# Attention scores from the query and key tensors in place, in four row groups of TensorE, in place of stacked copies

## The edit

The scores read the high and low parts where ScalarE and VectorE leave them: head group g lies in partitions 32g to 32g+31 of `q_hi`, `q_lo`, `k_hi` and `k_lo`, now tensors of their own. A round takes the four head groups, one to each group of 32 rows, each into its own bank, and three products are accumulated. The maxima are written into a matrix that is zero outside of each head's place (`row_of`); transposed and negated it is `shift`, a block-diagonal operand, and a fourth product with ones adds it to the transposed scores. The stacks, their transfers and the transfers of the maxima's row are gone. The units' order is by round: the first eight units of scores are now query block 0, the last eight block 1, and the exponentials 4 and 5 come behind the copies of the mask (`spread`).

```diff
@@ _unit_order
-    u += [("A", "maxT", 0), ("F", "ssq", 0), ("F", "normT", 0)]
+    u += [("A", "maxT", 0), ("F", "ssq", 0), ("A", "maxT", 1), ("F", "normT", 0)]
     u += [("A", "st", n) for n in range(4)]
-    u += [("F", "maskT", 0)] + [("A", "st", n) for n in range(4, 6)]
-    u += [("F", "spread", v) for v in range(4)] + [("A", "st", n) for n in range(6, 12)]
+    u += [("F", "maskT", 0)]
+    u += [("F", "spread", v) for v in range(4)] + [("A", "st", n) for n in range(4, 12)]
@@ tensors
-        q_stack = sb("q_stack", [HEADS, SEQ], F32R)
-        k_stack = sb("k_stack", [KV, SEQ], F32R)
-        maxima = sb("maxima", [TILES * HEADS])
-        minus_max = sb("minus_max", [P])
+        q_hi, q_lo = (sb(f"q_{k}", [CHUNKS, SEQ], F32R) for k in ("hi", "lo"))
+        k_hi, k_lo = (sb(f"k_{k}", [SEQ], F32R) for k in ("hi", "lo"))
+        maxima = sb("maxima", [TILES, GROUP, P])
+        shift = sb("shift", [TILES, GROUP, P], F32R)
+        ones_r = sb("ones_r", [P], F32R)
-        q_hi, q_lo = vecs[:, 0:CHUNKS, :], vecs[:, CHUNKS:ROUTES, :]
-        k_hi, k_lo = roped[:, 0, 0:SEQ], roped[:, 0, SEQ:2 * SEQ]
@@ transfers
-        def stack_queries(eng, g):
-
-            for part, qs in enumerate((q_hi, q_lo, q_hi)):
-                eng.dma_start(q_stack[part * HD:(part + 1) * HD, g * GROUP:(g + 1) * GROUP, :].bitcast(F32),
-                              qs[g * HD:(g + 1) * HD]).then_inc(S[f"stacked{g}"], 16)
-
-        def stack_keys(eng, g, name):
-            for part, ks in enumerate((k_hi, k_hi, k_lo)):
-                eng.dma_start(k_stack[part * HD:(part + 1) * HD, g, :].bitcast(F32),
-                              ks[g * HD:(g + 1) * HD]).then_inc(S[name], 16)
@@ which head and block a unit is
-            g, t, pair = u // 4, u // 2 % 2, u % 2
+            g, t, pair = u % 4, u // 8, u // 4 % 2
             return (GROUP * g + 2 * pair, GROUP * g + 2 * pair + 1), t
+        def row_of(h):
+
+            return h // GROUP * HD + h % GROUP
+
         def tile_of(u):
-            return (u, 0, 0) if u < KV else ((u - KV) // 2, 1 - (u - KV) % 2, 1)
+            return u % KV, int(KV <= u < 2 * KV), int(u >= KV)
@@ SyncE
-                    wait(sp, "minus_ready", i)
-                    for t in range(TILES):
-                        sp.dma_start(q_stack[SHIFT_ROW:SHIFT_ROW + 1, :, t * P:(t + 1) * P].bitcast(F32),
-                                     minus_max[t * HEADS:(t + 1) * HEADS, :]).then_inc(S["shift_stacked"], 16)
-                if "N" in here:
-                    wait(sp, "k_lo_ready", i + 1)
-                    wait(sp, "q_lo_ready", i + 1)
-                    for g in range(KV):
-                        stack_queries(sp, g)
-                        if here != "NX":
-                            stack_keys(sp, g, f"stacked{g}")
                 if here == "NX":
+                    wait(sp, "k_roped", 0)
                     load_x(1)
@@ TensorE
-                def scores(u):
-
-                    heads, t = heads_of(u)
-                    if u % GROUP == 0:
-                        g = heads[0] // GROUP
-                        if here == "ANX":
-
-                            pe.wait_ge(S[f"first_keys{g}"], 48)
-                            pe.sem_inc(S[f"stacked{g}"], 48)
-                        wait(pe, f"stacked{g}", i)
-                    ps = take("scores", u)
-                    for k, h in enumerate(heads):
-                        ins = nc.tensor.matmul(ps[:, k * SEQ:(k + 1) * SEQ],
-                                               q_stack[0:SHIFT_ROW, h, t * P:(t + 1) * P],
-                                               k_stack[0:SHIFT_ROW, h // GROUP, :], start=True, stop=True)
-                    ins.then_inc(S["scores_done"], 1)
+                def scores(r):
+
+                    units = range(KV * r, KV * r + KV)
+                    if r == 0:
+                        wait(pe, "k_lo_ready", i)
+                        wait(pe, "q_lo_ready", i)
+                    outs = [take("scores", u) for u in units]
+                    for k in range(2):
+                        for left, right in ((q_hi, k_hi), (q_lo, k_hi), (q_hi, k_lo)):
+                            for g, u in enumerate(units):
+                                heads, t = heads_of(u)
+                                rows = slice(g * HD, (g + 1) * HD)
+                                ins = nc.tensor.matmul(outs[g][:, k * SEQ:(k + 1) * SEQ],
+                                                       left[rows, heads[k] % GROUP, t * P:(t + 1) * P],
+                                                       right[rows, :], start=(left is q_hi and right is k_hi),
+                                                       stop=(right is k_lo), skip_group_check=True)
+                                if k == 1 and right is k_lo:
+                                    ins.then_inc(S["scores_done"], 1)
-                def maxima_transposed():
-                    wait(pe, "maxed", i)
-                    ps = take("maxT", 0)
-                    nc.tensor.transpose(ps[0:TILES * HEADS, 0:P], maxima[:, :], ident).then_inc(S["maxT_done"], 1)
+                def maxima_transposed(t):
+                    wait(pe, "maxed", i, HEADS * (t + 1))
+                    ps = take("maxT", t)
+                    for n_ in range(GROUP):
+                        ins = nc.tensor.transpose(ps[:, n_ * P:(n_ + 1) * P], maxima[:, t, n_, :], ident)
+                    ins.then_inc(S["maxT_done"], 1)
-                def scores_T(u):
-
-                    if u == 0:
-                        wait(pe, "shift_stacked", i)
-                    ps = take("st", u)
-                    g, kb, t = tile_of(u)
-                    nc.tensor.matmul(ps[:, :], k_stack[0:SHIFT_ROW + 1, g, kb * P:(kb + 1) * P],
-                                     q_stack[0:SHIFT_ROW + 1, g * GROUP:(g + 1) * GROUP, t * P:(t + 1) * P],
-                                     start=True, stop=True).then_inc(S["st_done"], 1)
+                def scores_T(r):
+
+                    units = range(KV * r, KV * r + KV)
+                    outs = [take("st", u) for u in units]
+                    for left, right in ((k_hi, q_hi), (k_hi, q_lo), (k_lo, q_hi), (ones_r, shift)):
+                        if left is ones_r and r < TILES:
+                            wait(pe, "shift_ready", i, r + 1)
+                        for u in units:
+                            g, kb, t = tile_of(u)
+                            rows, cols = slice(g * HD, (g + 1) * HD), slice(t * P, (t + 1) * P)
+                            ins = nc.tensor.matmul(
+                                outs[g][:, :], left[rows, 0:P] if left is ones_r else left[rows, kb * P:(kb + 1) * P],
+                                shift[rows, t, :, :] if left is ones_r else right[rows, :, cols],
+                                start=(left is k_hi and right is q_hi), stop=(left is ones_r), skip_group_check=True)
+                            if left is ones_r:
+                                ins.then_inc(S["st_done"], 1)
@@ TensorE's order
                 for v in range(4):
                     if A:
-                        for k in range(4):
-                            scores(4 * v + k)
+                        scores(v)
                     if F:
                         adapter_vecs(v)
                 if F:
                     base(0, 0, 4)
                 if A:
-                    maxima_transposed()
+                    maxima_transposed(0)
                 if F:
                     squared_norms()
+                if A:
+                    maxima_transposed(1)
+                if F:
                     base(0, 4, 12 if A else 6)
                     norms_transposed()
                     base(0, 12 if A else 6, 12)
                     base(1, 0, 3)
                 if A:
-                    for u in range(4):
-                        scores_T(u)
+                    scores_T(0)
                 if F:
                     base(1, 3, 5 if A else 3)
                     mask_transposed()
-                if A:
-                    for u in range(4, 6):
-                        scores_T(u)
-                if F:
                     base(1, 5 if A else 3, 9 if A else 5)
                     for v in range(4):
                         mask_spread(v)
...
                 elif A:
-                    for u in range(6, 12):
-                        scores_T(u)
+                    scores_T(1)
+                    scores_T(2)
                     attend(0)
                     attend(1)
@@ ScalarE
+                def shift_rows(t):
+
+                    wait(act, "maxT_done", i, t + 1)
+                    nc.scalar.mul(shift[:, t, :, :].rearrange("p n q -> p (n q)"), bank("maxT", t)[:, :], -1.0
+                                  ).then_inc(S["shift_ready"], 1)
                         nc.scalar.activation(squares[:, 2 * v:2 * v + 2, :], ps, ACT.Square).then_inc(S["squared"], 1)
-                        if v == 0 and "A" in here:
```

(60 more changed lines are left out.)

## The computation

```python
q, k = rms_norm(layernorm(x), q_w), rms_norm(ctx, k_w)            # q: 16 heads x 32, k and v: 4 x 32
q, k = rope(q), rope(k)
scores = einsum("bgnqd,bgkd->bgnqk", q, k) / sqrt(32)             # causal mask
x = x + tanh(g_xattn) * (softmax(scores) @ v).reshape(B, T, C) @ w_out.T
y = layernorm(x)
vecs = einsum("arh,bsh->bsar", A, y)                              # 64 adapters of rank 16
routes = one_hot(top_k(norm(vecs), 4)).sum / 4
v = einsum("bsa,bsar->bsr", routes, vecs)
delta = einsum("bsa,ajr,bsr->bsj", routes, B, v)
x = x + tanh(g_ffn) * (y @ W.T + bias + delta)
```

## Baseline

| | us |
|---|---|
| time, median of 3 runs (lowest to highest) | 509.8 (509.05 to 510.23) |
| span of the profiled execution | 507.5 |
| one step of the loop, in the profiled span | 55.7 to 55.8 |
| busy in the span: TensorE products | 439.4 (87%) |
| TensorE weight loads | 329.1 (65%) |
| VectorE | 402.5 (79%) |
| ScalarE | 152.7 (30%) |
| GpSimd | 154.2 (30%) |
| share of the chain that ended last: TensorE, VectorE, ScalarE | 55%, 28%, 4% |

### One profiled run, no edit

One profiled execution on the slowest core, in us unless ns is written; L12 is line 12 of the kernel. 1 busy time (PEld: TensorE's weight loads), 2 busy tenths in 40 slices (PEclk: granted clock), 3 DMA queues, 4 the chain that ended last, 5 costly groups with the idle time before them and its releaser, 6 DMA issues.

```text
span 507.5 us, 8482 instructions
## 1 busy us (share of the span) xinstructions
PE 439.4 (87%) x2678; PEld 329.1 (65%) x2678; DVE 402.5 (79%) x1099; ACT 152.7 (30%) x295; POOL 154.2 (30%) x144
## 2 busy tenths in 40 slices
PE   0256759997999899998999799998999799989987
PEld 0152239845886479745984589646975598458855
DVE  6979979689996989698987989698969963795061
ACT  0534511460136202540227102720145013610320
POOL 4466532124304412215204411323212420430131
PEclk9999897999999999999999999999999999999999
DMA  7684352104311252105301341115200431001001
GB/s 221 278 204 179 102 135 66 54 2 101 107 42 52 49 126 72 53 0 129 109 19 44 76 126 46 53 32 122 96 1 1 111 98 44 1 1 41 2 1 41
DMA packets 23445, 38.59 MB, mean 76 GB/s; under 512 B 4672, under 2 KB 11968, under 8 KB 23424
## 3 DMA queue, kind: packets, MB, share of 16 engines
q1 hardware_dynamic: 21888, 33.74, 24.2%
q10 hardware_dynamic: 1152, 4.19, 2.1%
q0 software_dynamic: 384, 0.39, 0.3%
HBM read 18.25 MB, written 4.19 MB: 44 GB/s over the span
## 4 chain that ended last, share of the span: by engine, by line
PE 55%; DVE 28%; issue 9%; ACT 4%; DMA 2%; SPq 2%; DVEq 0%; POOL 0%; ACTq 0%
PE acc L416 22%; PE bank L416 18%; DVE u_hi L938 9%; PE bank L442 6%; PE bank L536 3%; ACT probs L689 3%; DVE vecs L892 3%; DVE scratch L907 2%; DVE o_lo L925 2%; PE bank L467 2%; PE bank L427 2%; DVE vecs L945 1%; SPq L225 1%; DMA vecs<-in_kw 1%; DVE roped L833 1%
## 5 line engine op out<-in xcount | busy, mean ns | idle before, releaser
L861 DVE CUSTOM_DVE_ANT_0 probs<-bank,const 128x128 f32<-128x128 f32 (+1 forms) x256 | 74.6, 352 | 11.3 <-PE bank L442 9.5
L1107 POOL TENSOR_SCALAR_AFFINE_SELECT probs<-probs 128x512 f32<-128x512 f32 x64 | 43.8, 710 | 130.5 <-ACT probs L689 130.4
L1119 POOL TENSOR_TENSOR u_lo<-spread,v_lo 128x1024 fp32r<-128x1024 bf16 x16 | 44.2, 2785 | 81.7 <-DVE v_lo L930 81.7
L689 ACT ACTIVATE probs<-bank 128x512 f32<-128x512 f32 x96 | 51.0, 681 | 25.1 <-PE bank L503 25.1
L713 ACT ACTIVATE probs<-bank 128x512 f32<-128x512 f32 x32 | 19.1, 597 | 118.2 <-PE bank L416 118.2
L416 PE MATMUL acc<-w_b_hi,u_hi 128*128 128x512 f32 x128 | 36.9, 409 | 18.5 <-DVE u_hi L938 18.5
L442 PE MATMUL bank<-k_stack,q_stack 96*128 96x256 f32 x256 | 41.1, 307 | 7.5 <-PEq L438 6.2
L938 DVE TENSOR_TENSOR u_hi<-spread,v_hi 128x1024 fp32r<-128x1024 bf16 x16 | 46.3, 2932 | 0.0
L442 PEld LDWEIGHTS bank<-k_stack,q_stack 96*128 96x128 f32 x256 | 37.1, 209 | 9.9 <-PEq L438 6.9
L416 PE MATMUL bank<-yT_hi,w_a_hi 128*128 128x256 f32 x256 | 41.9, 287 | 0.0
L416 PE MATMUL bank<-yT_hi,w_a_lo 128*128 128x256 f32 x256 | 41.5, 285 | 0.0
(11 more groups left out here) (127 smaller groups left out, 828.5 us busy)
## 6 DMA issues: line engine op xcount, KB each, us to landing
q_stack<-vecs SPq DMA_DIRECT2D x96, 128.0 KB, 2.4
x_next<-in_x SPq DMA_DIRECT2D x8, 512.0 KB, 3.5
x_res<-in_x SPq DMA_DIRECT2D x8, 512.0 KB, 3.5
out<-x_out SPq DMA_DIRECT2D x16, 256.0 KB, 2.0
k_stack<-roped SPq DMA_DIRECT2D x84, 32.0 KB, 1.9
probs<-in_weights ACTq DMA_DIRECT2D x3, 512.0 KB, 8.5
ctx_next<-in_ctx SPq DMA_DIRECT2D x8, 128.0 KB, 3.3
in_yT<-in_weights ACTq DMA_DIRECT2D x2, 512.0 KB, 6.7
```

The source lines that it names most:

```text
L689: nc.scalar.activation(to, bank("st", u)[:, :], ACT.Exp).then_inc(S["exp_done"], 1)
L861: dve.tensor_tensor_reduce(slot, ps[:, k * SEQ:k * SEQ + keys], mask[:, 2 * P - keys:2 * P], 1.0, LOWEST, ALU.add, ALU.max, maxima[:, t * ...
L1107: pool.affine_select(out=block_, in_=block_, compare_op=ALU.is_ge, fill=0.0, base=0, pattern=[[0, GROUP], [1, P]], channel_multiplier=-1). ...
L1119: pool.tensor_tensor(u_lo[:, js, :], spread[:, js, :], v_lo[:, :].bitcast(F32).unsqueeze(1).broadcast_to([P, 4, SEQ]), ALU.mult).then_inc( ...
```

## On the chip

New time over old: 1.0279, so slower.

| | kernel before | kernel after |
|---|---|---|
| time, median of 4 runs, us | 509.43 | 524.04 (523.21 to 524.63) |
| ratio, with its 95% interval | | 1.0279 (1.0261 to 1.0297), slower |
| span of the profiled execution, us | 507.5 | 522.2 |
| mean step between the first and the seventh step with both layers, us | 55.65 | 57.65 |
| moved by transfers, MB | 38.59 | 22.75 |

The mean step is taken from the start of the norms' sum (the 16 instructions in column groups, one set in each step): 94.49 and 428.40 us before, 96.22 and 442.12 after, six steps apart. So 12.0 of the 14.7 us that the span grew lie between these points, 1.7 in front of them and 1.0 behind. The seventh of these steps is shared between the two ends, so 2.0 of those 2.7 us can be its own (an estimate from the mean step), and 0.7 us are left for the start and the end together.

What follows compares the result with a forecast made beforehand. It took TensorE to carry the chain of waits through the first third of a 55.8 us batch. Seven batches at 1.65 us add 11.5 us, the start saves 4: 509.8 + 11.5 - 4 = 517 us, range 500 to 531.

Steps and rivals of the forecast that it cites:

- Row groups' pace: First scores, 24 products of 32 rows a round: 0.06 us each, 1.44 us a round, about 2.0 us more a batch.
- The prediction's other side, full overlap: First scores in row groups: a product costs a quarter of 0.118 us, a round 0.71 us; kernel ends near 497 us.
- Its figure for no overlap, 565 us: First scores in row groups: if their products did not overlap at all, the kernel would be near 565 us.
- Transposed scores at no cost: Transposed scores in each step: 16 products of 512 columns take 0.96 us, what four took before.
- Transposes of the maxima, 0.8 us: Maxima's transposes in each step: eight take 1.09 us where one took 0.11, about 0.8 us more after overlap.
- Gain of the later exponentials, 1.15 us: Ahead of the mask's copies: two exponentials leave the chain, 0.99 us, with a gap beside it about 1.15 us saved.
- Gain at the start, 4 us: First scores without the stacks' transfers: done at 36.4 to 37 us instead of 38.7, VectorE some 4 us earlier at most.
- the forecast of 1.65 us a step: Each of seven batches with both layers: 2.0 + 0.8 - 1.15 = 1.65 us longer, 11.5 us in all.

## Looking back

### Why the prediction was right in direction and range and wrong in most of its terms

The kernel became slower, 524.0 us against a forecast of 517 us with a range of 500 to 531. The main cause, shown: each of the seven steps with both layers lasts 2.0 us longer (55.65 to 57.65 us); six of them, measured from the same point in each, hold 12.0 of the 14.7 us by which the profiled span grew. The 2.0 us are three costs less one gain. In the new kernel, undoing one thing at a time shortened the step by 0.78 us (first scores as eight products of 128 rows, bank by bank), by 1.00 us (transposed scores as four products, so that each unit ends by itself) and by 0.64 us (two transposes of the maxima instead of eight). All three together gave 2.45 us and 507.5 us in all, a step of 55.21 us. The later place of two exponentials, put alone into the kernel before, saved 0.41 us a step, to 55.24. The three costs less this gain are 2.42 - 0.41 = 2.01 us, against 2.00 measured. These last two kernels, one without and one with the stacks' transfers, have nearly the same step. The one without them still has one transpose more, worth 0.107 us, so the transfers had cost some 0.14 us a step (an estimate: 0.107 and the 0.03 between the steps), and the change could win no more than that by dropping them.

- **Row groups' pace: wrong.** The prediction put 0.06 us on each product, from the norms' sum in column groups with 0.0625 us an instruction, and so 1.44 us on a round and 2.0 us on a step. Measured: four products of 256 columns in 0.12 us, 0.03 each, and 0.92 us a round, a little less than the 0.95 before. The row it was taken from has 16 instructions for eight products of the program, in f32 and not in fp32r, so it was the pace of another kind of product. This term was the largest of the sum, and its mechanism was absent. The prediction's other side, full overlap, had the pace right and still missed by 27 us (497 us): beside the pace it counted the transposes and the gains, and nothing for the borders of a round, for taking four banks at once or for units that end together. Its figure for no overlap, 565 us, does not follow from its own terms: 24 products of 0.118 us are 2.83 us a round, 7.5 us a step more, and with the other terms 556 us.
- **What the first scores cost instead: not foreseen.** 0.53 us a step for going in and out of the row groups, and 0.25 us since a round takes four banks at once and waits for VectorE to leave the last of them. A round's products would need 0.72 us (six times 0.12), 0.23 less than before, but each passage costs about 0.2 us, half of it ahead of the border and half behind: 0.38 us a round, 0.15 net. The Trainium skill, TensorEngine Tiling (Array Packing), section Key Properties, says that a change of tiling mode, not of the tile within one, drains TensorE. The trace agrees as to the place: the loss stands only at the borders of a round.
- **Transposed scores at no cost: wrong.** The prediction put sixteen products at the 0.96 us of four. They took TensorE 1.14 us to its next instruction, against 0.94 before, the difference at the borders. What it left out altogether is when each unit ends. All four end together, so the first exponential starts 1.23 us behind the round's first product instead of 0.43, on the path that leads to the mask and VectorE. With this 0.80 us the transposed scores cost 1.00 us a step, the largest single cost. The Trainium skill, TensorE: Matmul & The Clock Gate, section Measured speedup vs the span model, states 3.07 times for four row groups of 32 rows at 512 columns. A round of transposed scores, of that size, comes near it here when counted to the next instruction (16 products of 0.233 us one by one would be 3.7 us, against 1.14, 3.3 times); within the round the trace shows four times.
- **Transposes of the maxima, 0.8 us: right.** Undoing six of eight gave 0.64 us, and the prediction's 0.8 was for seven.
- **Gain of the later exponentials, 1.15 us: too large.** 0.41 us. The next copies need a product of TensorE that waits for ScalarE's copy just ahead, and 0.48 us of waiting takes the exponentials' place.
- **Gain at the start, 4 us: absent.** The prediction had the stacks' transfers hold the first scores until 34.6 us. In the kernel before, half of them had run by then, from 29.70 us on, and VectorE took their maxima almost without a gap from 30.51 to 39.93 us. In the kernel after the scores do start 4.2 us earlier (25.5 against 29.7 us), but TensorE ends them at 38.9 us, not at 36.4 to 37, and the maxima end 1.7 us later. The four banks of a round out of six make TensorE and VectorE take turns (waits of 2.99, 1.50 and 2.30 us on VectorE's maxima). Rounds in two halves at the start alone brought the maxima's end from 41.65 to 38.51 us and the kernel from 524.0 to 521.5 us. Even without turns 4 us were not to be had: VectorE splits weights for 2.35 us ahead of its first maximum, at 28.63 us, 1.9 us earlier than before, and the 9.4 us that the maxima took before would end at 38.0 us from there (an estimate from these rows; another order of VectorE's work was not tried).

So the forecast of 1.65 us a step, against 2.00, came from +2.0 + 0.8 - 1.15, where the runs show +0.78 + 1.00 + 0.64 - 0.41: errors of both signs that cancelled, which was luck. The 4 us promised at the start are most of the 7 us by which the total was short.

Left open: 0.1 of the 1.00 us of the transposed scores, and how the 0.7 us outside of the seven steps divide between the start, the end and TensorE's clock.

### What to carry to other kernels

Packing four small products side by side left TensorE's work here nearly as it was, but it changes when results are ready: four units finish together and take four buffers together. Where the next engine works unit by unit on the critical path, that delay (here 0.8 us a step) and the turn-taking for too few banks cost more than the copies that the packing saves, when those copies were hidden. Before counting a removed transfer as a gain, look at which wait it ended: here 16 MB of transfers went away, and a step was hardly shorter for it (55.21 us without them, 55.24 us with them, in kernels that are otherwise nearly alike). And an order change that rides along should be timed alone: here it was the one gain, and it was to be had without the rest.

### What the runs showed of the hardware

- Four fp32r products of 32 rows and 256 columns in the four row groups run in 0.12 us, the time of one, weight loads of 128 columns included; with 512 columns in 0.23 us. The prediction had expected half of that overlap.
- The passage between 32-row and full-height products costs about 0.2 us each way. Going in, the last four full-height products take 0.57 us instead of 0.48 and the first four small ones 0.22 instead of 0.12; coming out, the last four small ones 0.21 instead of 0.12 and the first four full-height ones 0.58 instead of 0.48. The same 0.2 us also stands once a step in the kernel before, which has no row groups there, behind the third round of scores; its cause is open:

```profile
250.23 2.84 PE bank L416 x24
...
254.02 3.05 PE bank L416 x24
```

- TensorE's clock at the start differed from one profiled execution to the next. Between 73 and 84 us the mean granted clock was 0.57 of full speed in the kernel after, 0.69 before, and 0.84 with the first attention step in halves. This is not shown to be an effect of the halves: with the first scores unpacked in later steps, in a program that is the same up to 74 us, it was 0.84 as well, and with the transposed scores unpacked or with fewer transposes 0.69. At the lower level of 1.2 GHz four products of 256 columns in row groups take 0.21 us, at 2.4 GHz 0.12. The columns of these answers are: stretch, its length, busy time of TensorE, weight loads, VectorE, ScalarE and GpSimd, granted clock, share of the DMA engines, GB/s. First the kernel after, then the one with halves:

```profile
73.00:84.00 11.00, 8.90 (x77) 8.02 (x78) 8.50 (x33) 1.57 (x3) 3.41 (x3) 0.57 0.05 13
```

```profile
42.00:60.00 18.00, 14.33 (x97) 6.23 (x98) 17.62 (x30) 11.45 (x20) 12.63 (x12) 1.00 0.21 67
73.00:84.00 11.00, 10.12 (x116) 9.48 (x120) 10.49 (x49) 1.74 (x5) 3.36 (x2) 0.84 0.14 49
```

- The granted clock of an early stretch can be at odds with the products in it. With halves it reads 1.00 from 42 to 60 us, but four products of 512 columns in row groups follow each other at 0.43 us there, where in the later steps they take 0.23. The pace of products of a known kind is the better witness:

```profile
50.20 0.63 PE L494 MATMUL bank<-q_lo,k_hi 32*128 32x512 f32 x4
50.63 0.63 PE L494 MATMUL bank<-q_hi,k_lo 32*128 32x512 f32 x4
51.06 0.63 PE L494 MATMUL bank<-shift,ones_r 32*128 32x512 f32 x4
```
